# A residual input added in the output stage instead of beside the ternary product

## The edit

The load of the tile of x moves from the main stage to the output stage, where eight buffers `xb` take it; they lie in memory that the main stage has left. The eviction of a ternary tile adds the bias alone and waits for its buffer's earlier store itself. In the output stage a new operation `residual` adds the tile of x to the loaded sum. It runs for tile n + 4 right behind the addition of output tile n.

```diff
+        NXB = 8
+        xb = [over(f"xb{k}", 512, F32, "qT" if k < 4 else "kpb0", 2048 * (k % 4)) for k in range(NXB)]
...
-            def load_xT(k):
-                _, o, tb = F_LIST[k]
-                if k >= 3:
-                    sp.wait_ge(d_y[k % 3], 16 * (k // 3))
-                sp.dma_start(out=xy[k % 3][:],
-                             in_=ap["XT"][o * 128:(o + 1) * 128, tb * 512:(tb + 1) * 512]
-                             ).then_inc(d_x[k % 3], 16)
...
-            sp.wait_ge(p_turn, TURN[("x", NT - 1, 1)] + 1)
-            load_xT(0)
...
-                key = main_job(s)
-                if key and key[0] == "F" and F_NO[key] + 1 < len(F_LIST):
-                    load_xT(F_NO[key] + 1)
...
+            sp.wait_ge(a_eg, NU)
+            sp.wait_ge(p_s, NU)
             for n in range(64):
...
                 sp.dma_start(out=yb[n % NYB][:],
                              in_=y_dram[o * 128:(o + 1) * 128, tb * 512:(tb + 1) * 512]
                              ).then_inc(d_yb[n % NYB], 16)
+                if n >= NXB:
+                    sp.wait_ge(v_r, n - NXB + 1)
+                sp.dma_start(out=xb[n % NXB][:],
+                             in_=ap["XT"][o * 128:(o + 1) * 128, tb * 512:(tb + 1) * 512]
+                             ).then_inc(d_xb[n % NXB], 16)
...
-                ve.wait_ge(d_x[k % 3], 16 * (k // 3 + 1))
                 ve.wait_ge(p_job, n + 1)
-                ve.scalar_tensor_tensor(xy[k % 3][:], jbank(BANK[n]), bias[:, o:o + 1], xy[k % 3][:],
-                                        ALU.add, ALU.add).then_inc(v_job, 1)
+                if k >= 3:
+                    ve.wait_ge(d_y[k % 3], 16 * (k // 3))
+                else:
+
+                    ve.wait_ge(p_turn, TURN[("x", NT - 1, 1)] + 1)
+                ve.tensor_scalar(xy[k % 3][:], jbank(BANK[n]), bias[:, o:o + 1], None, ALU.add).then_inc(v_job, 1)
...
+            def residual(n):
+
+                ve.wait_ge(d_yb[n % NYB], 16 * (n // NYB + 1))
+                ve.wait_ge(d_xb[n % NXB], 16 * (n // NXB + 1))
+                ve.tensor_tensor(yb[n % NYB][:], yb[n % NYB][:], xb[n % NXB][:], ALU.add).then_inc(v_r, 1)
+
+            for n in range(4):
+                residual(n)
             for n in range(64):
-                ve.wait_ge(d_yb[n % NYB], 16 * (n // NYB + 1))
+                ve.wait_ge(v_r, n + 1)
                 ve.wait_ge(p_o, n + 1)
                 k = n % 8
                 bank = ps_s[:, k * 512:(k + 1) * 512] if k < 4 else (ps_t + ps_j)[k - 4][:, :]
                 ve.tensor_tensor(yb[n % NYB][:], bank, yb[n % NYB][:], ALU.add).then_inc(v_o, 1)
+                if n + 4 < 64:
+                    residual(n + 4)
```

More of the change, by code:

```diff
@@ L370, in build_program @@
         d_qf = sem("d_qf")
-        d_x = [sem(f"d_x{k}") for k in range(3)]
+        d_xb = [sem(f"d_xb{k}") for k in range(8)]
         d_y = [sem(f"d_y{k}") for k in range(3)]
@@ L402, in build_program @@
         v_pc = sem("v_pc")
+        v_r = sem("v_r")
         v_o = sem("v_o")
```

## The computation

```python
xn = _layernorm(x, axis=-1)
x = x + _L0_attn_ref(xn, Wq, Wk, Wv, Wo, head_scales) + _L0_ffn_ref(xn, weight, bias)
...
# _L0_attn_ref: 8 query heads, 2 key/value heads, head size 256, causal
out = softmax(scores) @ v
geo_out = softmax(geo) @ v
out = out + scales * (geo_out - out)
return out @ Wo
# _L0_ffn_ref
q_weight = ternary_quantize(weight)
return einsum('bsi,oi->bso', x, q_weight) + bias
```

## The kernel as it stood

| what | before |
|---|---|
| median of 3 runs (lowest to highest) | 1229.6 us (1228.58 to 1238.71) |
| profiled execution, its time | 1230.8 us |
| profiled execution, span of the slowest core | 1229.3 us |
| spans of the 8 cores | 1209.7 to 1229.3 us |
| TensorE (PE) busy | 1086.9 us, 88% |
| VectorE (DVE) busy | 755.1 us, 61% |
| ScalarE (ACT) busy | 525.1 us, 43% |
| HBM read, written | 131.22 MB, 41.98 MB |
| addition of a tile in the output stage, mean | 683 ns |

### One profiled run, no edit

How to read it: one execution, slowest core, us unless ns; L and a number is a source line. 1 busy time by engine, 2 the same in 40 slices (tenths; PEclk the granted TensorE clock), 3 DMA queues, 4 the chain that set the end, 5 groups by cost and what they waited for, 6 DMA issues and landing times.

```text
span 1229.3 us, 18526 instructions; the slowest of 8 cores (1209.7 to 1229.3 us)
## 1 busy us (share of the span) xinstructions
PE 1086.9 (88%) x5416; PEld 508.6 (41%) x5416; DVE 755.1 (61%) x1685; ACT 525.1 (43%) x982; POOL 165.4 (13%) x285
## 2 busy tenths in 40 slices
PE   0799998798998998998989999998958589999997
PEld 0345544344444444444444444443423234444443
DVE  3556646697788788778778788678756602111211
ACT  2344423475475565566566566556544500000000
POOL 3000000101211211201211111110021003111211
PEclk9999998899999999999989999999988689999999
DMA  9955113957968957967987987994897397984452
GB/s 187 245 139 184 48 41 89 163 146 165 187 144 167 187 128 166 182 151 157 182 174 154 195 192 148 165 187 99 162 154 133 65 327 188 233 262 137 146 169 79
DMA packets 254371, 197.50 MB, mean 161 GB/s; under 512 B 185016, under 2 KB 213816, under 8 KB 252224
## 3 DMA queue, kind: packets, MB, share of 16 engines
q1 hardware_dynamic: 206752, 116.57, 44.4%
q0 software_dynamic: 47520, 79.74, 29.1%
HBM read 131.22 MB, written 41.98 MB: 141 GB/s over the span
## 4 chain that ended last, share of the span: by engine, by line
PE 72%; DMA 9%; DVE 7%; issue 6%; ACT 2%; SPq 1%; POOL 0%; another core or an unknown queue 0%; DVEq 0%; ACTq 0%; POOLq 0%
PE ps_t L641 14%; PE ps_j L641 13%; PE ps_s L764 9%; PE ps_t L741 6%; PE ps_s L723 5%; PE ps_j L764 4%; PE ps_t L764 4%; PE ps_s L724 4%; PE ps_s L641 4%; PE ps_s L627 3%; DVE nmx L966 3%; PE ps_j L741 3%; DMA wv<-WV 3%; DMA pt<-es 3%; DMA wf<-WF 1%
## 5 line engine op out<-in xcount | busy, mean ns | idle before, releaser
L1082 ACT ACTIVATE es<-ps_s,nmx 128x128 bf16<-128x128 f32 (+15 forms) x128 | 149.2, 1165 | 207.3 <-DVE nmx L966 196.5
L966 DVE TENSOR_REDUCE nmx<-ps_s 128x1 f32<-128x128 f32 (+15 forms) x128 | 164.9, 1288 | 72.7 <-PE ps_s L726 72.6
L1070 ACT ACTIVATE eg<-kpb,nmg,qp 128x128 bf16<-128x128 bf16 (+14 forms) x120 | 148.7, 1239 | 77.5 <-DVE es L982 77.5
L723 PE MATMUL ps_s<-kT,qT 128*128 128x512 bf16 (+2 forms) x320 | 120.2, 376 | 53.7 <-ACT es L1082 51.7
L641 PE MATMUL ps_t<-xnT,qf 128*128 128x512 bf16 x512 | 118.5, 385 | 11.5 <-DMA qf<-tern 11.5
L724 PE MATMUL ps_s<-kT,qT 128*128 128x512 bf16 (+2 forms) x320 | 117.8, 380 | 0.0
L641 PE MATMUL ps_j<-xnT,qf 128*128 128x512 bf16 x512 | 115.7, 379 | 0.0
L641 PE MATMUL ps_j<-xnT,wq 128*128 128x512 bf16 x480 | 111.0, 385 | 0.0
L641 PE MATMUL ps_t<-xnT,wq 128*128 128x512 bf16 x480 | 110.2, 383 | 0.0
L982 DVE TENSOR_TENSOR es<-es,eg 128x128 bf16<-128x128 bf16 (+15 forms) x128 | 92.8, 725 | 13.7 <-DVE es L980 0.5
L993 DVE TENSOR_TENSOR yb<-ps_s,yb 128x512 f32<-128x512 f32 x32 | 19.9, 683 | 119.5 <-PE ps_s L764 119.5
(11 more groups left out here) (161 smaller groups left out, 1625.9 us busy)
## 6 DMA issues: line engine op xcount, KB each, us to landing
xt<-X SPq DMA_DIRECT2D x16, 1024.0 KB, 9.4
wf<-WF POOLq DMA_DIRECT2D x32, 512.0 KB, 7.0
xy<-XT SPq DMA_DIRECT2D x64, 256.0 KB, 5.2
y_dram<-xy POOLq DMA_DIRECT2D x64, 256.0 KB, 4.9
yb<-y_dram SPq DMA_DIRECT2D x64, 256.0 KB, 5.7
OUTT<-yb POOLq DMA_DIRECT2D x64, 256.0 KB, 3.6
cs<-CS SPq DMA_DIRECT2D x36, 256.0 KB, 4.7
wq<-WQ POOLq DMA_DIRECT2D x32, 256.0 KB, 8.8
```

Source lines behind the costliest of these rows:

```text
L723: pe.matmul(o, q0, kT[:, k0:k0 + w], start=True, stop=False)
L966: ve.reduce_max(nmx[s % 2][:], ps_s[:, b0:b0 + (s % NT + 1) * 128], AX.X, negate=True).then_inc(v_mx, 1)
L1070: ac.activation(e[:, 0:kl - 128], kpb[h % 2][:, 0:kl - 128], AF.Exp, bias=nmg[:, s:s + 1], scale=qp[:, s:s + 1], accum_out=sm[:, 2:3])
L1082: ac.activation(es[s % 3][:, 0:kl], ps_s[:, b0:b0 + kl], AF.Exp, bias=nmx[s % 2][:], accum_out=sm[:, 0:1]).then_inc(a_es, 1)
```

## Measured

New time over old: 1.0129, so slower.

The changed kernel takes 1.0129 times the time of the kernel before, with a 95% interval of 1.0065 to 1.0193. With 1230.88 us before (the median of six runs), that is about 1246.7 us, 15.9 us more (8.0 to 23.8). The plain median of its six runs, 1263.83 us, also contains four longer runs, in some of which the cores of one die had a lower clock; the ratio leaves those four out and so rests on two runs of the changed kernel. The profiled execution took 1237.75 us.

What follows compares the result with a forecast made beforehand. The prediction took the chain scores, maximum, exponential to bound the main stage and TensorE the output stage. Its sum was 1229.6 - 4 + 4, about 1230 us, no change within 1%, with a range of 1214 to 1246 us.

Steps and rivals of the forecast that it cites:

- the loss in the output stage: Output stage: VectorE's slack at the first eight tiles is about used up by waits for residual loads; 4 us lost.
- The rate: Output stage: new loads add half of 154 GB/s, about 231 GB/s, share near 0.77 after 1100 us; before that 0.97 already.
- The place of the residual: Output stage: tile 10 reuses the first buffer; its residual stands ahead of tile 7's addition, using up about 0.4 us slack.
- The moment: Output stage: a second VectorE operation per tile, about 0.7 us, fits, as VectorE is busy 7.45 of 50 us.
- the tight place: Output stage: the first eight tiles end together; tile 10's residual precedes tile 7's addition, needed by TensorE about 14 us later.
- VectorE's price: Output stage: one added VectorE operation per tile costs about 0.7 us, judged by the present addition.
- The main stage's gain: Before the output stage: moving 64 loads out saves about a quarter of TensorE's 19.5 us transfer waits; 4 us gained.
- The rival named in the prediction: Output stage, 1020 to 1100 us: three blocks of four tiles each stall TensorE 6 us; 1246 us; slower-by-over-1% chance 0.26.

## Review

### Why the prediction was wrong

The forecast was no change: 1230 us, 4 us gained in the main stage and 4 us lost in the output stage. Measured was 1.3% slower (1.0129, from 1.0065 to 1.0193). On the profiles the gain was 8.0 us and the loss 19.5 us.

**The main cause.** The 64 loads of x, 256 KB each, now start in the stretch in which the DMA engines are already nearly full with the second half of Wo, the stored sums and the output (a share of 0.83 to 0.98 from 1000 to 1100 us before, on the eight cores). The DMA engines can't deliver them at the pace at which VectorE needs them, and VectorE, whose operations run in order, then releases TensorE's banks late. With the x loads left out after the first eight tiles the output stage took 237.8 us instead of 251.0, in the mean over the cores (231.5 before): 13.2 of the 19.5 us. With the second half of Wo not loaded, and every buffer and wait kept, it took 238.8 us, which gives back 12.2 us; the two add up to more than the loss, so it is their sum that is too much. With sixteen instead of ten buffers for the stored sums it took 250.3 us, so the round of such a buffer is not what binds; the eight buffers of x were not varied, but the queue that issues the loads never waited for one of them in the changed kernel.

The bytes cost so much only together with the place of the residual, four tiles ahead of its own addition. With the residual late and x loaded for the first eight tiles only, the stage took 236.2 us. All loads alone added 5.6 us to that (241.8), the place alone 1.6 us (237.8), and both together 14.8 us (251.0).

**The step that failed: the loss in the output stage, put at 4 us, measured 19.5 us.** Three things were mis-read in it.

- *The rate.* The prediction saw that the DMA share was 0.97 at 257 GB/s from 1050 to 1100 us and that the new loads add some 77 GB/s, half of the 154 GB/s of the steady stretch behind it. It did not add the two. The sum is 334 GB/s (296 to 327 on the other cores, which moved 219 to 250 GB/s there before), and in the changed kernel full DMA engines moved 228 to 286 GB/s from 1000 to 1050 us and 244 to 277 GB/s from 1050 to 1100 us on the eight cores. The rest became a backlog: from 1100 to 1150 us, where a share of 0.77 was forecast, it was 0.92 at 279 GB/s on the slowest core (0.85 to 0.92 on all).
- *The place of the residual.* It was seen that a residual four tiles ahead makes additions wait for later loads, but as one stall of a single round of the buffers. With the residual right ahead of its own addition and all loads kept, the stage took 241.8 us, 9.2 us less than with four tiles ahead; without the later x loads the same move was worth only the 1.6 us above. So the place costs where loads come slowly: an addition then waits for the loads of three further tiles, 1.6 MB of sums and x, which at about 250 GB/s would be an estimated 6 us. That link was only argued.
- *The moment.* "A second operation fits, as VectorE is busy 7.45 of 50 us" is an average. When the first eight tiles end together, all banks are full and TensorE waits for four additions. With residuals between them TensorE waited 3.82 us there instead of 1.23, and its next 32 matmuls took 8.71 us instead of 7.07, with a granted clock of 0.83 from 1014 to 1024 us. This cost 4.2 us even in the kernel without the later x loads and with the residual late. The prediction named the end of the first eight tiles as the tight place, but put the stall at the addition of tile 7, which TensorE needs 14 us later. It came at the fourth addition, 3.50 to 12.12 us on the eight cores of the changed kernel; at tile 7 TensorE stalled on four of them only, by 0.9 to 3.7 us.

VectorE's price itself was right: 0.7 us was put down for one residual, and the page shows 688 ns. The Trainium skill, in "VectorE: DVE Perf Modes", section "The TRN2 errata", gives 691 ns for an fp32 tensor_tensor addition of 512 elements; the trace agrees.

VectorE's timeline on core 0 of the changed kernel has all three at once (at first the first, second and fourth addition, with a residual between; then two tiles from the middle of the stretch):

```profile
1002.93 0.69 DVE L1000 TENSOR_TENSOR yb<-ps_s,yb 128x512 f32<-128x512 f32 x1 [1.15 <-PE ps_s L760]
1004.92 0.69 DVE L991 TENSOR_TENSOR yb<-yb,xb 128x512 f32<-128x512 f32 x1 [1.31 <-DMA xb<-XT]
1005.53 0.68 DVE L1000 TENSOR_TENSOR yb<-ps_s,yb 128x512 f32<-128x512 f32 x1
...
1008.40 0.68 DVE L1000 TENSOR_TENSOR yb<-ps_s,yb 128x512 f32<-128x512 f32 x1
...
1031.12 0.69 DVE L991 TENSOR_TENSOR yb<-yb,xb 128x512 f32<-128x512 f32 x1 [4.84 <-DMA xb<-XT]
1031.73 0.68 DVE L1000 TENSOR_TENSOR yb<-ps_s,yb 128x512 f32<-128x512 f32 x1
1035.97 0.69 DVE L991 TENSOR_TENSOR yb<-yb,xb 128x512 f32<-128x512 f32 x1 [3.55 <-DMA xb<-XT]
1036.58 0.68 DVE L1000 TENSOR_TENSOR yb<-ps_s,yb 128x512 f32<-128x512 f32 x1
```

TensorE's waits for it on the same core:

```profile
1009.23 8.39 PE L760 MATMUL ps_s<-aoT,wo0a 128*128 128x512 bf16 x32 [4.90 <-DVE yb L1000]
1042.07 8.75 PE L760 MATMUL ps_s<-aoT,wo1a 128*128 128x512 bf16 x32 [3.73 <-DVE yb L1000]
1059.14 0.59 PE L760 MATMUL ps_t<-aoT,wo1a 128*128 128x512 bf16 x2 [1.41 <-DVE yb L1000]
1077.02 8.62 PE L760 MATMUL ps_s<-aoT,wo1a 128*128 128x512 bf16 x32 [3.90 <-DVE yb L1000]
```

From the first addition at 1002.93 to the fourth at 1008.40 us 5.5 us pass, and TensorE goes on at 1009.23, right behind it. From 1020 to 1076 us twelve additions pass, one in 4.7 us, each when a load has landed, while TensorE makes a tile in 3.4 us; so it stalls again and again. The four waits are 13.9 us. The three long ones are each followed by 32 matmuls that take 8.4 to 8.75 us instead of 7.07, another 4.5 us. Less the 1.2 us that TensorE waited before, this is 17.2 us of the 17.7 us that this core's stage grew by.

The loads on SyncE's queue lengthened the stores on GpSimd's queue too: on core 0 an output store landed after 6.9 us in the median instead of 4.0 us in the output stage, and after 5.0 us with x loaded for the first eight tiles only. The lines of before, of the changed kernel and of that run (count, KB each, us to landing):

```profile
OUTT<-yb POOLq DMA_DIRECT2D x64, 256.0 KB, 4.0
```

```profile
OUTT<-yb POOLq DMA_DIRECT2D x64, 256.0 KB, 6.9
```

```profile
OUTT<-yb POOLq DMA_DIRECT2D x64, 256.0 KB, 5.0
```

The Trainium skill, in "DMA: Bandwidth & Descriptors", section "Issuing engines are not separate DMA queues", says that transfers started by different engines run on the same 16 DMA engines and interleave; the trace agrees.

**The main stage's gain** was of the predicted kind and larger: 8.0 us on the profiles where 4 us were forecast, put down as about a quarter of 19.5 us (which would be 4.9) that TensorE waited for transfers on the slowest core. With the main stage's part alone, x loaded and added nowhere, the kernel took 0.9895 times the time of before (0.9857 to 0.9933), 12.9 us less, with an output stage of 231.5 us as before. Over the eight cores, 190 to 960 us, TensorE waited 5.9 us in the mean for the transposed probabilities of one of the two buffers (`ptb`) before and 0.8 us after, and for the ternary weights 7.7 us before and 6.8 us after. So most of the gain is the probabilities' wait, of which core 1 shows the reason. Before, the queue that issues the transposes, SyncE's, waited for stores of the ternary product first, and TensorE then stood still for 8.0 us until a transpose had landed (SyncE's wait, 190 to 240 us):

```profile
SPq L437 <- DMA y_dram<-xy: 8.4, 2, 7.2
```

This wait, 41.2 to 50.5 us per core before from 190 to 960 us, no longer exists in the changed kernel. The smaller DMA share in the middle of the stage earned nothing: from the 17th to the 113th of the 128 units the row maxima took 573.7 us before and 573.3 us after, in the mean over the cores. The eviction did not get cheaper by dropping one input: 746 ns in the median for both forms.

**The rival named in the prediction,** three blocks that stall by 6 us and 1246 us in sum, is what happened in kind and size: 1.0129 times 1230.88 us is 1246.7 us. It was given a chance of 0.26, and a sum of the two rates would have pointed to it. That the two times agree to 1 us is luck, with an interval of 8 us to either side and a main-stage gain of twice the forecast in between. The 15.9 us of the timed runs and the 11.5 us of the profiles differ by less than the interval; one execution each stands behind the latter.

### What to carry to other kernels

When a load is moved into another stage, add its rate to what the DMA engines move in the fullest stretch of that stage, not in its mean or its steady part. Here a share of 0.97 left no room for another 77 GB/s, and six more buffers gave back less than 1 us. Ask at which moment the receiving engine is on the path: an operation that fits into the average can stand between two additions that TensorE is waiting for. An operation that is moved ahead takes its wait with it: on an engine that works in order, the work behind it then waits for data that it does not need.

### What the hardware showed beyond that

A stall of a few microseconds costs more than itself. After TensorE had waited 3.73 us on core 0 of the changed kernel, the next 32 matmuls took 8.75 us instead of 7.07, single ones 632 ns instead of 380, and the granted clock of 1040 to 1050 us was 0.83, a mixture of 2.4 GHz and its other level, 1.2 GHz. Behind other waits nothing fell: on core 3 32 matmuls behind a wait of 2.17 us took 7.07 us, on core 5 so did 32 behind one of 3.25 us. Yet on core 6 32 matmuls behind a wait of 2.44 us took 8.75 us, so the length of the wait alone does not decide it.

The cores differ far more where DMA engines are full than elsewhere. Where TensorE bound the output stage it took 231.3 to 231.6 us on eight cores; with sixteen buffers and all loads, 237.4 to 259.7 us.
